# ScalarE casts the transposed context ahead of the routing's exponentials, and the last group's feed-forward gets its own order of instructions

### What is the reference?

```python
x = x + _L0_gnn_ref(_layernorm(x), adj, ...)     # x: (64, 128, 384), adj: (64, 128, 128)
x = x + _L0_ffn_ref(_layernorm(x), ...)

def _L0_gnn_ref(x, attn_bias, ...):              # 8 heads of 48
    attn = softmax(q @ k.T * scaling + attn_bias)
    ctx = attn @ v
    x = _rmsnorm(x + (ctx @ wo + bo), alpha1, gamma1)
    ff = silu(x @ w1 + b1) @ w2 + b2             # 384 -> 1536 -> 384
    return _rmsnorm(x + ff, alpha2, gamma2)

def _L0_ffn_ref(x, ...):                         # a soft mixture: 8 groups of 16 slots, 4 experts each
    xn = _l2norm(x) * scale * gamma_in
    logits1 = einsum(xn, phi)
    disp1 = softmax(logits1, over tokens); comb1 = softmax(logits1, over slots)
    slots = einsum(xn, disp1)
    yn = _l2norm(slots) * scale * gamma2
    ...                                          # second routing, experts, and the two combinations back
```

### What was edited?

In every turn of the loop ScalarE casts the first half's transposed context before both exponentials of the routing, where it stood between them. VectorE casts the fourth piece of the hidden layer (`h_hi(m, 3)`) after the low part of the second half's transposed context, where it stood before it. For the body with M and without A each engine gets a list of its own, `last_group`, with the same steps in another order. In the body with R alone ScalarE issues one small exponential at the start. GpSimd's two helpers `feed_forward_bias` and `input_plus_gamma` hold code that stood in the body.

```diff
 # TensorE
+            def last_group(m, r):
+                up(m, 0); up(m, 1); up(m, 2); down(m, 0); up(m, 3); down(m, 1); xnT_step(r, 0, None); up(m, 4)
+                xnT_step(r, 1, None); logits(r); down(m, 2); logits_T(r); up(m, 5); down(m, 3); down(m, 4)
+                weights_T(r); down(m, 5); slots(r, 0); slots(r, 1)
             def body(a, m, r, n):
                 A, M, R, N = (v is not None for v in (a, m, r, n))
+                if M and not A:
+                    return last_group(m, r)
 # ScalarE
+            def last_group(m, r):
+                silu(m, 0); silu(m, 1); square(r, 0, "z", z2_ok, xn, zms, zss); square(r, 1, "z", z2_ok, xn, zms, zss)
+                silu(m, 2); silu(m, 3); xnT_step(r, 0); silu(m, 4); xnT_step(r, 1); logits(r); silu(m, 5)
+                comb_exp(r); disp_exp(r); weights_T(r)
+                square(m, 0, "f", f_ok, f_sb, fms, fss, D ** -0.5); square(m, 1, "f", f_ok, f_sb, fms, fss, D ** -0.5)
+                square(r, 0, "s", sl_ok, yn, sms, sss); square(r, 1, "s", sl_ok, yn, sms, sss)
...
+                if M and not A:
+                    return last_group(m, r)
+                if R and not A:
+                    nc.scalar.activation(warm[:, 0:1], nhalf[:, 0:1], ACT.Exp)
...
                 if A: prob_T(a, 1)
-                if R: comb_exp(r)
                 if A: hi_T(a, 0, U_CT, cT[0][:], ch)
-                if R: disp_exp(r)
+                if R: comb_exp(r); disp_exp(r)
                 if M: silu(m, 2); silu(m, 3)
                 if A: hi_T(a, 1, U_CT, cT[0][:], ch)
 # VectorE
+            def last_group(m, r):
+                h_hi(m, 0)
+                norm_stats(r, xo, 1, f_sb, st2, mv2, st2_ok, mv2_ok)
+                dve.wait_ge(r_full.sem, r_full.at(r - 1, 7))
+                h_hi(m, 1)
+                for t in range(GT): centre(r, t, f_sb, xn, mv2, rstd2, rstd2_ok, z2_ok)
+                h_hi(m, 2); r_scale(r); h_hi(m, 3); row_max(r); slot_max(r); h_hi(m, 4); h_hi(m, 5)
+                comb_norm(r); disp_recip(r); f_sum(m, 0); f_sum(m, 1); slot_rows(r, 0); slot_rows(r, 1)
+                f_scale(m, 0); yn_scale(r, 0); f_scale(m, 1); yn_scale(r, 1)
...
                 if A: context(a, 1); residual(a, 0)
-                if M: h_hi(m, 2); h_hi(m, 3)
+                if M: h_hi(m, 2)
                 if A: lo_T(a, 1, U_CT, cT[0][:], cT[1][:], ch, cl)
+                if M: h_hi(m, 3)
                 if N: z_step(n, 0)
 # GpSimd
+            def feed_forward_bias(m, t):
+                ...
+            def input_plus_gamma(m):
+                ...
+            def last_group(m, r):
+                h_lo(m, 0)
+                power(r, 2, mv2_ok, mv2[:, :, 1], eps_ln, rstd2[:, 0, :], rstd2[:, 1, :], ve2, rstd2_ok, 1)
+                h_lo(m, 1)
+                power(r, 2, zss, zms[:, :, 0], eps, zms[:, :, 1], zms[:, :, 2], zve, zrs, 1)
+                h_lo(m, 2); feed_forward_bias(m, 0); h_lo(m, 3); feed_forward_bias(m, 1); h_lo(m, 4)
+                h_lo(m, 5); input_plus_gamma(m)
+                for t in range(GT):
+                    power(m, t + 1, fss, fms[:, t, 0:1], eps, fms[:, t, 1:2], fms[:, t, 2:3], fve, frs, t + 1)
+                for t in range(GT):
+                    power(r, t + 1, sss, sms[:, t, 0:1], eps, sms[:, t, 1:2], sms[:, t, 2:3], sve, srs, t + 1)
```

More of the change, by code:

```diff
@@ L1013, in y_shift @@
                 nc.gpsimd.tensor_tensor(y[:, t, :], y[:, t, :], rows["gamma1"][:], ALU.add).then_inc(y_ok.sem, 1)
+            def feed_forward_bias(m, t):
+                pool.wait_ge(y_ok.sem, y_ok.at(m, t + 1))
+                if past(m, 1):
+                    pool.wait_ge(f_ok.sem, f_ok.at(m - 1, t + 1))
+                nc.gpsimd.tensor_tensor(yb[:, t, :], y[:, t, :], rows["b2"][:], ALU.add).then_inc(yb_ok.sem, 1)
+            def input_plus_gamma(m):
+                pool.wait_ge(res_landed.sem, res_landed.at(m, 16))
+                for t in range(GT):
+                    nc.gpsimd.tensor_tensor(x_res[:, t, :], x_res[:, t, :], rows["gamma2"][:], ALU.add).then_inc(xg.sem, 1)
@@ L1025, in body @@
-                if R: power(r, 2, zss, zms[:, :, 0], eps, zms[:, :, 1], zms[:, :, 2], zve, zrs, 1)
[L1026 to L1030, removed]
+                if M: feed_forward_bias(m, 0); feed_forward_bias(m, 1)
+                if R: power(r, 2, zss, zms[:, :, 0], eps, zms[:, :, 1], zms[:, :, 2], zve, zrs, 1)
@@ L1031, in body @@
+                if M: h_lo(m, 0); h_lo(m, 1); input_plus_gamma(m)
                 if first(a): weight_lo(W1)
```

### Where does the old version spend its time?

How to read it: one execution, slowest core, us unless ns; L and a number is a source line. 1 busy time by engine, 2 the same in 40 slices (tenths; PEclk the granted TensorE clock), 3 DMA queues, 4 the chain that set the end, 5 groups by cost and what they waited for, 6 DMA issues and landing times. The chain is left out here.

```text
span 3013.6 us, 63195 instructions
## 1 busy us (share of the span) xinstructions
PE 2846.0 (94%) x21971; PEld 2743.8 (91%) x21971; DVE 1886.5 (63%) x3027; ACT 1511.7 (50%) x3990; POOL 1497.8 (50%) x1492
## 2 busy tenths in 40 slices
PE   5999999999999999999999848998999999999996
PEld 4999999999999999999999837997999999999993
DVE  3566666666666666666666425664777777777764
ACT  4554555455454545545454425765545544555540
POOL 4344443444444354444435425552667677676760
PEclk7999999999999999999999969999999999999999
DMA  4001010110101011010100024452766666666799
GB/s 145 19 26 47 26 47 24 35 38 26 47 26 47 24 33 40 26 47 26 47 24 32 31 79 138 136 141 81 226 212 207 205 207 211 211 205 205 255 313 340
DMA packets 276738, 320.70 MB, mean 106 GB/s; under 512 B 17304, under 2 KB 275608, under 8 KB 276504
## 3 DMA queue, kind: packets, MB, share of 16 engines
q1 hardware_dynamic: 267320, 307.17, 32.5%
q10 hardware_dynamic: 9344, 12.59, 1.1%
HBM read 260.97 MB, written 58.72 MB: 106 GB/s over the span
## 5 line engine op out<-in xcount | busy, mean ns | idle before, releaser
L1626 PE MATMUL u_bank<-x_in,x_w 128*128 128x256 f32 x4608 | 574.0, 283 | 5.7 <-DVE x_w L1720 5.7
L1626 PEld LDWEIGHTS u_bank<-x_in,x_w 128*128 128x128 f32 x4608 | 569.1, 192 | 5.8 <-issue 5.8
L1004 POOL TENSOR_TENSOR hT_lo<-h_tmp,hT_hi 128x512 fp32r<-128x512 f32 x192 | 247.2, 1288 | 453.4 <-DVE hT_hi L866 452.2
L1789 POOL TENSOR_TENSOR x_aT<-x_act,x_aT 128x512 fp32r<-128x512 f32 x128 | 299.5, 2340 | 181.0 <-ACT x_aT L1697 181.0
L365 PE MATMUL m_bank<-yT_hi,w_hi 128*128 128x256 f32 x1152 | 341.4, 296 | 1.2 <-ACT h_tmp L677 1.2
L1688 ACT ACTIVATE x_gelu<-u_bank,x_b1T 128x256 f32<-128x256 f32 x256 | 121.9, 476 | 408.6 <-PE u_bank L1626 408.6
L1785 POOL TENSOR_TENSOR x_w<-expert_raw,x_w 128x768 fp32r<-128x768 f32 x128 | 274.2, 2142 | 103.8 <-DVE x_w L1728 103.8
L365 PE MATMUL m_bank<-yT_hi,w_lo 128*128 128x256 f32 x1152 | 323.6, 281 | 0.0
L365 PE MATMUL m_bank<-yT_lo,w_hi 128*128 128x256 f32 x1152 | 323.4, 281 | 0.0
L677 ACT ACTIVATE h_tmp<-m_bank,b1c 128x256 f32<-128x256 f32 x384 | 157.2, 471 | 265.3 <-PE m_bank L365 264.9
L1638 PE MATMUL o_bank<-x_w,x_aT 128*128 128x384 f32 x1536 | 287.8, 335 | 1.8 <-POOL x_aT L1789 1.8
(11 more groups left out here) (216 smaller groups left out, 6944.6 us busy)
## 6 DMA issues: line engine op xcount, KB each, us to landing
expert_raw<-in_L_ffn_w_dram SPq DMA_DIRECT2D x384, 384.0 KB, 4.8
ws_raw<-in_L_ffn_w_slot_dram SPq DMA_DIRECT2D x32, 576.0 KB, 6.7
x_in<-in_x_dram SPq DMA_DIRECT2D x32, 384.0 KB
x_res<-in_x_dram SPq DMA_DIRECT2D x32, 384.0 KB, 4.1
residual<-f_sb SPq DMA_DIRECT2D x32, 384.0 KB, 2.5
yn<-yn_sb SPq DMA_DIRECT2D x32, 384.0 KB, 2.5
expert_out<-x_o SPq DMA_DIRECT2D x64, 192.0 KB, 3.0
slots2T<-residual SPq DMA_DIRECT2D x8, 1536.0 KB, 11.5
```

The lines of the kernel that those rows point to most:

```text
L1004: nc.gpsimd.tensor_tensor(hT[i % 3][1][:], h_tmp[i % 2][:], hT[i % 3][0][:].bitcast(F32), ALU.subtract).then_inc(hl.sem, 1)
L1626: mm = pe.matmul(u_bank[n % BANKS][:, g, :], w1s[i % 2][a][:, c, g, c2 * P:(c2 + 1) * P], xT[e % 2][b][:, c, :], start=c == 0 and j == 0, ...
L1789: nc.gpsimd.tensor_tensor(aTs[i % 2][1][:], aT[i % 2][:], aTs[i % 2][0][:].bitcast(F32), ALU.subtract).then_inc(al.sem, 1)
```

### What were the times without the change?

| what | value |
|---|---|
| time, median of 3 runs | 3015.89 us (3012.40 to 3016.84) |
| profiled execution, first to last instruction | 3013.6 us |
| TensorE matmul busy | 2846.0 us (94%) |
| VectorE busy | 1886.5 us (63%) |
| ScalarE busy | 1511.7 us (50%) |
| GpSimd busy | 1497.8 us (50%) |
| granted TensorE clock, mean | 0.977 |
| from 1000 to 1100 us (the loop): TensorE busy | 99.21 us |
| from 1700 to 1780 us (the drain): TensorE busy | 12.18 + 15.25 + 11.76 + 9.77 us |
| granted TensorE clock in those four stretches of 20 us | 0.83, 0.83, 0.92, 0.50 |

### What did the forecast say?

TensorE was taken to bound the loop, busy for 99.21 us from 1000 to 1100 us. The loop's 22 us, the drain's 15 us and the table load's 0.8 us made 38 us together: 2978 us, range 2966 to 2998 us.

### Faster or slower?

The kernel now needs 0.92% less time.

The kernel after takes 2988.45 us (median of 4 runs, 2984.91 to 2990.53) against 3015.39 us before in the same session: 26.9 us less, a ratio of 0.9908 with a 95% interval of 0.9895 to 0.9920.

What follows compares the result with a forecast made beforehand.

Steps and rivals of the forecast that it cites:

- TensorE's two waits for the low part of the transposed context vanish: In the loop, TensorE's one repeated wait, twice in each of 29 turns, 13.8 us in all, should vanish.
- Each wait costs more than its idle time, since the pipeline drains and fills: At the loop's output projections: about 0.45 us lost plus 0.1 us at the next matmul; first wait about 0.3 us.
- ScalarE's total work is unchanged, so nothing behind it comes later: In the loop, ScalarE's later work is not delayed; an estimated 0.75 us for each of 29 turns gives 22 us.
- VectorE's 1.46 us cast no longer stands ahead: In the loop, this cast no longer precedes the subtraction, so the wait at the second output projection should vanish.
- The last group's body is 15 us shorter, with the first down projection some 5 us earlier: In the drain: last routing's statistics at about 1741 instead of 1756.21 us; casting first starts the projection some 5 us earlier.
- The early exponential hides a table load and is worth 0.8 us: In the last routing, it hides most of a 1.28 us table load, worth 0.8 us.
- Slower, if the delayed cast pushes back the norm chain by 2 us a turn: In the loop, delayed cast and GpSimd's subtraction cost +36 us, less 16 us from the drain: 3036 us; chance of slower 0.04.

### Why the forecast had the direction and the drain, and twice the loop's gain

The change took 26.9 us off (2988.45 us against 3015.39 us), where I had forecast 38 us, with a range that held it. The main cause of the gain is the last group's own order: with the loop's two edits put back the kernel still ran 16.6 us faster than before. The rest, some 10 us, is the loop's turn of 52.412 instead of 52.784 us, 29 times (10.8 us by the traces).

- *TensorE's two waits for the low part of the transposed context vanish.* They did: the weight loads' 23.3 us of waiting for it are gone from the trace, and the second output projection follows its neighbour after 0.12 instead of 0.57 us.
- *Each wait costs more than its idle time, since the pipeline drains and fills; by the forecast's terms 0.45 + 0.1 + 0.3 = 0.85 us a turn.* The size held: when I left out part of the work on ScalarE and GpSimd for which TensorE then waited, with TensorE's work unchanged, the turn fell by 0.931 us from before and the kernel took 2972.51 us. That such a loss is the pipeline's draining and filling is the reading of these spacings; no run shows it apart.
- *ScalarE's total work is unchanged, so nothing behind it comes later, and about 0.75 us of each turn are kept, 22 us in all.* This is the term that failed, and nearly the whole miss: 0.372 us were kept, 10.8 us. Nothing came later, but the inputs hardly came earlier either. The third SiLU stands behind both exponentials and a 1.28 us table load, and starts 18.3 us after the turn's scores on TensorE as before. GpSimd's fifth subtraction stands behind its normalisation chain, and the sixth behind VectorE's sixth cast; both came only 0.15 us earlier in the turn. TensorE, early by 0.35 us at the first output projection, then waited for the SiLU (0.26 us of that lost again), and early by 0.66 and 0.47 us ahead of the last two down projections, waited for GpSimd twice. In the weight loads' waits 23.1 us of new lines stand where 23.3 us stood. I had judged a loop in which TensorE was busy for 99.21 of 100 us as bound by TensorE alone, and had not set the ends of the other engines' chains beside the new, earlier times of TensorE.
- *VectorE's 1.46 us cast no longer stands ahead.* True, and it shrank to 0.51 us. That edit alone took 0.202 us off the turn, ScalarE's alone 0.205 us; after seeing the result I expected ScalarE's edit alone to bring nothing, which was wrong too.
- *The last group's body is 15 us shorter, with the first down projection some 5 us earlier.* 15.1 us, and 6.2 us for that projection, counted from the routing's statistics. The forecast had no term for the clock; the trace shows 0.99 granted in that body against 0.86 before, so that 4.2 us of the gain are the same matmuls run faster and 10.8 us are idle time removed. To that extent it is luck that the total met the 15 us.
- *The early exponential hides a table load and is worth 0.8 us.* The size was right and the cause wrong. From the logits to the first exponential 0.84 us were gained, as ScalarE's 1.28 us table load no longer stands there; but the early exponential took 0.19 us and loaded nothing. The table was in place already, since the last group's new list runs every SiLU ahead of its exponentials. The last routing as a whole shortened by 1.3 us; the other 0.45 us are its transposes at a granted clock of 1.00 instead of 0.50. With the same drain and part of the loop's work left out, the clock there was 0.50, and the last routing was 0.84 us shorter than before.
- *Slower, if the delayed cast pushes back the norm chain by 2 us a turn.* It did not: counted from the turn's scores on TensorE, GpSimd's first bias addition starts at 22.72 us after and 22.75 us before.

### What carries over to other kernels?

When waits of a nearly full engine are closed, its next instructions come earlier, and the gain is kept only as far as every later input is ready that much earlier too: go down the engine's list and compare each input's end with the new start before multiplying a gap by the number of turns. Read the waits of the weight loads and the spacing from start to start as well, since a wait shorter than the pipelined end of the matmul ahead shows no idle time on the matmul's own line (here 0.64 instead of 0.36 us from start to start, with none shown). Bodies that drain a software pipeline deserve an order of their own: here one body gave more than 29 turns of the loop. When a table load vanishes, look where the table was loaded instead, before crediting the instruction that was meant to load it.

### What did the runs show of the hardware?

VectorE's cast of 128x512 numbers took 0.42 us alone, but 1.46 us when GpSimd's subtraction was running at its start; it then ended 0.29 us after that subtraction (1582.29 + 1.29 against 1582.41 + 1.46 before the change). The subtraction before the change:

```profile
1582.29 1.29 POOL L1004 TENSOR_TENSOR hT_lo<-h_tmp,hT_hi 128x512 fp32r<-128x512 f32 x1 [9.96 <-DVE hT_hi L866]
```

In the kernel after, the same cast comes 1.07 us into the subtraction, takes 0.51 us and ends again 0.29 us after it (1569.83 + 1.29 against 1570.90 + 0.51). VectorE's busy time fell from 1886.5 to 1851.6 us over the kernel with the same 3027 instructions. The Trainium skill, "SBUF — State Buffer", section "SBUF: two separate sides", calls the port pair that VectorE and GpSimd share an exclusive lock, held for a whole instruction by whichever starts first, where VectorE's operation is in a 2-port performance mode or has two inputs in SBUF. These times agree with that, if the cast ran in such a mode, which no run shows by itself: its end follows the subtraction's end by 0.29 us both times, whether it started 0.12 or 1.07 us into it, so it waits and does not merely run slower. So a busy engine's time in such a row can be a wait for another engine that no list of waits shows.
